# Operator overlap at three seams of a Mamba-plus-FFN layer: earlier tile loads, split row buffers, a pause in the gating, a longer lag in paired rows

## The edit

- The buffers are laid out again, so that tile slots 60 to 63 lie in a place that is free once the scan is done. Five of the eight groups' loads can be issued before FFN1 ends, and group 5 whole at FFN1's last slab; group 6 follows at FFN1's end, and group 7 right behind the store of the last row of a, ahead of the rows of s, m*s and x.
- The weight slab of row 1 waits for group 6, and the first loads of y and gate for group 7.
- s and m*s have buffers of their own per half, and those of the second half are loaded three rows earlier.
- Gating runs in rows 2 to 13 and 18 to 27; it was in rows 0 to 21. The sums of its squares move from rows 24 and 25 to 28 and 29.
- Paired rows run 5 groups apart, not 4, in FFN2 and at out_proj's start; the store of the first of two paired rows is issued after group 2, not 3.
- The last row of out_proj runs one block of 512 tokens after the other, each evicted when it is done.

```diff
-    slots = ([*range(16, 47), 0, 1, 2, 3, *range(6, 16), *range(47, 64), 4, 5])
+    slots = [*range(16, 47), 60, 61, 62, 63, *range(0, 4), *range(6, 16), *range(47, 60), 4, 5]
     def place(s):
-        return 2048 * s if s < 47 else 113728 + 2048 * (s - 47)
+        return 2048 * s if s < 47 else 113728 + 2048 * (s - 47) if s < 60 else 56384 + 2048 * s
...
-    w2slab = [V(97344, 64 * 128, BF16), V(148544, 64 * 128, BF16)]
-    r2 = [V(164928 + i * 4096, 1024, F32) for i in range(3)]
-    s1h, msh = V(177216, 1024, F32), V(181312, 1024, F32)
-    yacc = V(185408, L, F32)
-    ych = [V(193600 + i * 2048, 1024, BF16) for i in range(3)]
-    gch = [V(199744, 1024, BF16), V(201792, 1024, BF16), norm_slab[:, 0:1024]]
+    w2slab = [V(97344, 64 * 128, BF16), V(140352, 64 * 128, BF16)]
+    r2 = [V(156736 + i * 4096, 1024, F32) for i in range(3)]
+    s1h = [V(169024, 1024, F32), V(195648, 1024, F32)]
+    msh = [V(173120, 1024, F32), V(199744, 1024, F32)]
+    NG = 36
+    yacc = V(187456, L, F32)
+    ychs = [[V(o + i * 2048, 1024, BF16) for i in range(3)] for o in (195648, 169024)]
+    gch0 = [V(201792, 1024, BF16), V(175168, 1024, BF16)]
+    gch12 = [V(177216, 1024, BF16), norm_slab[:, 0:1024]]
     ysq = norm_slab[:, 1024:2048]
...
-    rch = [V(o, 2048, F32) for o in (164928, 173120, 156736)]
-    otmp = [V(181312, 512, F32), V(183360, 512, F32)]
+    woslab = [V(o, 32 * 128, BF16) for o in (169024, 97344, 105536, 140352)]
+    rch = [V(o, 2048, F32) for o in (156736, 195648, 148544)]
+    otmp = [V(164928, 512, F32), V(166976, 512, F32)]
...
+    def ych(n):
+        return ychs[n >= NG][n % 3]
+    def gch(n):
+        return gch0[n >= NG] if n % 3 == 0 else gch12[n % 3 - 1]
     def row2(u):
         return u if u < NK else u - 2 if u < NK + 2 else u - NK - 2
-    def pair(r):
+    def pair(r, lag):
         order = []
-        for t in range(12):
+        for t in range(8 + lag):
             if t < 8:
                 order.append((r, t))
-            if t >= 4:
-                order.append((r + 1, t - 4))
+            if t >= lag:
+                order.append((r + 1, t - lag))
         return order
     def alone(r):
         return [(r, j) for j in range(8)]
-    order2 = ([x for u in range(14) for x in alone(u)] + pair(14) + pair(16)
-              + [x for u in range(18, 30) for x in alone(u)] + pair(30))
-    order3 = pair(0) + [x for m in range(2, NK) for x in alone(m)]
+    order2 = ([x for u in range(14) for x in alone(u)] + pair(14, 5) + pair(16, 5)
+              + [x for u in range(18, 30) for x in alone(u)] + pair(30, 5))
+    def gate_items(u):
+        n = 3 * (u - 2) if u < 16 else 3 * (u - 6)
+        return range(n, min(n + 3, 64)) if 2 <= u < 14 or 18 <= u < 28 else range(0)
+    order3 = pair(0, 5) + [x for m in range(2, NK - 1) for x in alone(m)]
...
@@ -424,12 +440,13 @@
                     e.wait_ge(S[f"y_st{i}"], 16 * 16)
                 for j in range(4):
                     a_load(j, 0)
+                a_load(4, 0, runs[4][:2])
             if (m, tb) == (142, 0):
                 e.wait_ge(S["mmp"], U0 + d)
-                a_load(4, 0)
+                a_load(4, 0, runs[4][2:])
             if (m, tb) == (144, 0):
                 e.wait_ge(S["mmp"], U0 + d)
-                a_load(5, 0, runs[5][:1])
+                a_load(5, 0)
             for i in at(d, 4):
                 g, c = step(i)
                 if c % 2 == 1:
...
@@ -442,10 +459,10 @@
         e.wait_ge(S["mmp"], 4 * NT)
-        a_load(5, 0, runs[5][1:])
         a_load(6, 0)
         e.wait_ge(S["act"], 4 * 96)
         e.dma_start(out=a_s[63], in_=arow[1][:, :]).then_inc(S["row_st1"], 16)
+        a_load(7, 0)
         def x_rows(u):
...
@@ -456,9 +473,9 @@
         def ln_rows(half):
             t = slice(half * 1024, (half + 1) * 1024)
-            e.dma_start(out=s1h[:, :], in_=s_s[:, t].broadcast_to([128, 1024])
+            e.dma_start(out=s1h[half][:, :], in_=s_s[:, t].broadcast_to([128, 1024])
                         ).then_inc(S["s1_ld"], 16)
-            e.dma_start(out=msh[:, :], in_=ms_s[:, t].broadcast_to([128, 1024])
+            e.dma_start(out=msh[half][:, :], in_=ms_s[:, t].broadcast_to([128, 1024])
                         ).then_inc(S["ms_ld"], 16)
         def out1(u):
...
@@ -466,7 +483,9 @@
             e.wait_ge(S["ev2"], u + 1)
             e.dma_start(out=out1_s[m][:, half * 1024:(half + 1) * 1024],
                         in_=r2[u % 3][:, :]).then_inc(S[f"o1_st{u % 3}"], 16)
-            if u == NK - 1:
+            if u == NK - 3:
+                e.wait_ge(S["gated"], NG)
+                e.wait_ge(S["yg_st0"], 16 * (NG // 3))
                 ln_rows(1)
             if 1 <= u < 2 * NK - 2:
...
@@ -477,7 +496,6 @@
         ln_rows(0)
         for u in range(3):
             x_rows(u)
-        a_load(7, 0)
         for u in range(2 * NK):
             half = u // NK
             if u in (NK - 2, 2 * NK - 2):
@@ -496,7 +514,7 @@
                         for k, n in runs[j]:
                             e.dma_start(out=tiles(k, n), in_=yg_s[k:k + n].transpose([1, 0, 2])
                                         ).then_inc(S[f"t_ld{j}"], 16)
-                    if j == 3:
+                    if j == 2:
                         out1(u)
             else:
                 out1(u)
...
@@ -590,7 +608,7 @@
         ssd_done(e, S)
         for u in (*range(NK), *range(NK + 2, 2 * NK)):
             if u == 1:
-                e.wait_ge(S["mmp"], 4 * NT)
+                e.wait_ge(S["t_ld6"], 16 * len(runs[6]))
             if u >= 2:
                 e.wait_ge(S["mm2"], u - 1)
...
@@ -771,9 +789,9 @@
                 mm.then_inc(S["mm2"], 1)
             elif u % NK == NK - 1:
                 mm.then_inc(S["mm2_tail"], 1)
-            if j == 7 and u in (24, 25):
-                h = u - 24
+            if j == 7 and u in (28, 29):
...
@@ -803,6 +821,15 @@
                                   start=(k == 0), stop=(k == 31))
             if j == 7:
                 mm.then_inc(S["mm3"], 1)
+        m = NK - 1
+        e.wait_ge(S[f"wo_ld{m % 4}"], 16 * (m // 4 + 1))
+        e.wait_ge(S["oadd"], 4 * (m - 1))
+        for tb in range(4):
+            for k in range(32):
+                mm = e.matmul(pb[4 * ((m + 1) % 2) + tb], woslab[m % 4][:, k * 128:(k + 1) * 128],
+                              q4(tile64[2 * k + tb // 2], tb % 2), start=(k == 0), stop=(k == 31))
+            mm.then_inc(S["mm3"], 1)
...
@@ -999,33 +1026,45 @@
         for i in range(2):
             e.wait_ge(S[f"row_st{i}"], 16 * 48)
         def gate_load(n):
-            e.dma_start(out=gch[n % 3][:, :],
+            e.dma_start(out=gch(n)[:, :],
                         in_=gate_s[n // 2][:, (n % 2) * 1024:(n % 2) * 1024 + 1024]
                         ).then_inc(S[f"g_ld{n % 3}"], 16)
         def y_load(n):
-            e.dma_start(out=ych[n % 3][:, :],
+            e.dma_start(out=ych(n)[:, :],
                         in_=y_s[n // 2][:, (n % 2) * 1024:(n % 2) * 1024 + 1024]
                         ).then_inc(S[f"y_ld{n % 3}"], 16)
+        def gated_out(n):
+            e.wait_ge(S["gated"], n + 1)
+            e.dma_start(out=yg_s[n], in_=gch(n)[:, :]).then_inc(S[f"yg_st{n % 3}"], 16)
+        e.wait_ge(S["t_ld7"], 16 * len(runs[7]))
         for n in range(3):
             y_load(n)
             gate_load(n)
         for n in range(64):
+            if n == NG:
+                gated_out(n - 1)
+                e.wait_ge(S["res"], 2 * NK)
+                e.wait_ge(S["ev2"], NK + 1)
+                for q in range(n, n + 3):
+                    y_load(q)
+                    if q > n:
+                        e.wait_ge(S[f"yg_st{q % 3}"], 16 * (q // 3))
+                    gate_load(q)
             e.wait_ge(S[f"y_ld{n % 3}"], 16 * (n // 3 + 1))
             if n >= 1:
                 e.wait_ge(S["yacc"], n)
-            e.activation(ysq[:, :], ych[n % 3][:, :], AF.Square).then_inc(S["ysq"], 1)
-            if n >= 1:
-                e.wait_ge(S["gated"], n)
-                e.dma_start(out=yg_s[n - 1], in_=gch[(n - 1) % 3][:, :]
-                            ).then_inc(S[f"yg_st{(n - 1) % 3}"], 16)
-                if n + 2 < 64:
+            e.activation(ysq[:, :], ych(n)[:, :], AF.Square).then_inc(S["ysq"], 1)
+            if n >= 1 and n != NG:
+                gated_out(n - 1)
+                if n + 2 < NG or NG + 2 < n + 2 < 64:
                     y_load(n + 2)
                     e.wait_ge(S[f"yg_st{(n - 1) % 3}"], 16 * ((n - 1) // 3 + 1))
                     gate_load(n + 2)
-        e.wait_ge(S["gated"], 64)
-        e.dma_start(out=yg_s[63], in_=gch[0][:, :]).then_inc(S["yg_st0"], 16)
+        gated_out(63)
         for h in range(2):
             t = slice(h * 1024, (h + 1) * 1024)
...
@@ -1310,27 +1349,27 @@
             if u % NK == 0:
                 e.wait_ge(S["s1_ld"], 16 * (half + 1))
                 e.wait_ge(S["ms_ld"], 16 * (half + 1))
```

(41 more changed lines are left out.)

## The program it belongs to

```python
xn = layernorm(x)                                  # x: 8 x 2048 x 2048, one sequence per core
out = x + attn(xn) + ffn(xn)

def ffn(xn):                                       # W1: 8192 x 2048, W2: 2048 x 8192
    a = gelu(clip(round((xn @ W1.T) / 0.1), -32768, 32767) * 0.1)
    return a @ W2.T

def attn(xn):                                      # mamba2_forward
    proj = rmsnorm(xn, norm_w) @ in_proj_w.T       # X, dt, B, C, gate
    X, B, C = silu(rmsnorm(conv(...), conv_norm_w))
    Y = ssd_chunk_scan(X, A, B, C, 256)            # 2048 x 4096
    Y = rmsnorm(Y, out_norm_w) * silu(gate)
    return xn + Y @ out_proj_w.T
```

## Where the time went without the edit

| what | value |
|---|---|
| median of 3 runs (lowest to highest) | 3994.71 us (3891.25 to 4110.8) |
| the profiled execution's own time | 3892.57 us |
| span of its slowest core (core 1); fastest core | 3891.0 us; 3855.3 us |
| TensorE matmul busy, share of the span | 3678.6 us, 95% |
| TensorE busy and granted clock, 2500 to 2550 us | 27.43 of 50 us, 0.75 |
| the same, 2950 to 3000 us | 28.44 of 50 us, 0.76 |
| the same, 3400 to 3450 us | 39.72 of 50 us, 0.90 |
| DMA share and GB/s, 2850 to 2900 us / 2950 to 3000 us / 3300 to 3350 us | 0.83, 197 / 0.98, 300 / 0.52, 104 |
| after 3880 us: TensorE, VectorE busy | 1.99 us, 5.26 us in 8 operations |

### One profiled run, no edit

How to read it: one execution, slowest core, us unless ns; L and a number is a source line. 1 busy time by engine, 2 the same in 40 slices (tenths; PEclk the granted TensorE clock), 3 DMA queues, 4 the chain that set the end, 5 groups by cost and what they waited for, 6 DMA issues and landing times.

```text
span 3891.0 us, 53003 instructions; the slowest of 8 cores (3855.3 to 3891.0 us)
## 1 busy us (share of the span) xinstructions
PE 3678.6 (95%) x18888; PEld 1686.6 (43%) x18888; DVE 1867.6 (48%) x2427; ACT 1418.5 (36%) x1584; POOL 120.0 (3%) x238
## 2 busy tenths in 40 slices
PE   5799999998799999999999999799997999989999
PEld 2244444443444444444444444344443444434444
DVE  5577777773222566666666665343332331111212
ACT  3344334345455776766767765110010000000000
POOL 0000000000200000000000000000000000000000
PEclk7899999999999999999999999899998999999999
DMA  5143333234888555555555557788889885784441
GB/s 153 60 87 76 69 73 76 66 73 119 228 241 238 136 141 126 135 132 133 139 136 130 133 133 176 216 187 184 179 199 277 188 162 120 138 245 125 104 124 65
DMA packets 275522, 556.83 MB, mean 143 GB/s; under 512 B 66361, under 2 KB 132025, under 8 KB 267329
## 3 DMA queue, kind: packets, MB, share of 16 engines
q1 hardware_dynamic: 219730, 347.44, 29.1%
q0 software_dynamic: 27504, 155.46, 25.1%
q10 hardware_dynamic: 28032, 50.53, 4.2%
HBM read 535.50 MB, written 173.31 MB: 182 GB/s over the span
## 4 chain that ended last, share of the span: by engine, by line
PE 71%; DMA 16%; DVE 4%; SPq 4%; issue 2%; ACT 2%; ACTq 0%; DVEq 0%
PE pb L651 45%; PE pb L800 8%; DMA yg_s<-arena 7%; PE pb L768 5%; DMA yg_s<-norm_slab 4%; PE ps L768 3%; PE ps L800 3%; DMA xt_s<-arena 3%; SPq L363 2%; PE ps L705 1%; PE pb L718 1%; PE pb L737 1%; DVE arena L1088 1%; PE pb L729 1%; DMA arena<-a_s 1%
## 5 line engine op out<-in xcount | busy, mean ns | idle before, releaser
L651 PE MATMUL pb<-arena 128*128 128x512 bf16 (+1 forms) x9280 | 2069.5, 382 | 57.4 <-DVE arena L1092 36.0
L651 PEld LDWEIGHTS pb<-arena 128*128 128x128 bf16 (+1 forms) x9280 | 908.4, 98 | 1140.0 <-issue 92.0
L768 PE MATMUL pb<-arena 128*128 128x512 bf16 x2688 | 589.1, 381 | 24.7 <-DMA arena<-a_s 23.9
L768 PEld LDWEIGHTS pb<-arena 128*128 128x128 bf16 x2688 | 263.9, 98 | 347.8 <-issue 35.7
L800 PE MATMUL pb<-arena 128*128 128x512 bf16 x1536 | 379.6, 384 | 11.0 <-DMA arena<-yg_s 11.0
L768 PE MATMUL ps<-arena 128*128 128x512 bf16 x1408 | 311.7, 383 | 30.0 <-DMA arena<-a_s 26.2
L1135 DVE TENSOR_SCALAR arena<-pb 128x512 f32<-128x512 f32 x256 | 176.2, 688 | 297.6 <-PE pb L651 295.3
L1018 ACT ACTIVATE norm_slab<-arena 128x1024 bf16<-128x1024 bf16 x64 | 67.6, 1057 | 628.1 <-DMA yg_s<-arena 365.0
L1327 DVE TENSOR_TENSOR arena<-arena,norm_slab 128x1024 f32<-128x1024 f32 x64 | 78.3, 1223 | 377.2 <-ACT norm_slab L1018 376.7
L1131 DVE TENSOR_TENSOR arena<-pb,arena 128x512 f32<-128x512 f32 x128 | 87.8, 690 | 333.4 <-PE pb L651 318.9
L867 ACT ACTIVATE arena<-arena 128x2048 bf16<-128x2048 bf16 x48 | 91.7, 1910 | 407.5 <-DVE arena L1155 407.5
(11 more groups left out here) (137 smaller groups left out, 2749.5 us busy)
## 6 DMA issues: line engine op xcount, KB each, us to landing
arena<-w2t POOLq DMA_DIRECT2D x30, 2048.0 KB, 17.9
arena<-w_in POOLq DMA_DIRECT2D x80, 512.0 KB, 5.5
arena<-w1t POOLq DMA_DIRECT2D x64, 512.0 KB, 6.1
a_s<-arena SPq DMA_DIRECT2D x64, 512.0 KB, 4.6
arena<-es_s SPq DMA_DIRECT2D x120, 256.0 KB, 4.0
arena<-xt_s SPq DMA_DIRECT2D x128, 224.0 KB, 4.6
craw_s<-arena SPq DMA_DIRECT2D x48, 512.0 KB, 3.0
xt_s<-arena SPq DMA_DIRECT2D x128, 160.0 KB, 5.5
```

The lines of the kernel that those rows point to most:

```text
L651: mm = e.matmul(bank[0:w, :], wsl[m % NW][:, k * w:(k + 1) * w], q4(xn[k], tb), start=(k == 0), stop=(k == NK - 1))
L768: mm = e.matmul(pb[2 * (u % 3) + tb], w2slab[u % 2][:, k * 128:(k + 1) * 128], q4(tile64[k], tb), start=(k == 0), stop=(k == 63))
```

## A guess before measuring

TensorE was taken to bound the kernel, stopping at three seams for tiles not yet landed. The terms 27 + 23 - 3 + 4 = 51 us off 3891 gave about 3840; predicted 3838 us, between 3812 and 3882.

## Timing with the edit

New time over old: 0.9876, so faster.

| | us |
|---|---|
| the kernel before, the three executions that are compared | 3891.25, 3891.7, 3896.02 |
| the changed kernel, the two executions that are compared | 3840.79, 3848.33 |
| ratio, changed to before | 0.9876, 95% interval 0.9847 to 0.9904 |
| median of all six executions, changed / before | 4235.73 / 3945.36 |

The medians can't be compared with the other times, because in some executions of either kernel, four of the six of the changed one, the four cores of one die (cores 0 to 3 or 4 to 7) or of both run at a lower granted clock (0.81 to 0.93 of full speed in the changed kernel, against 0.98), and so of its profiled execution, 4108.07 us, only cores 0 to 3, at 0.98, are read here. The changed kernel is 1.2% faster, 48 us of some 3,890 (0.0124 x 3,890).

A forecast was written before the change was run, and what follows sets the result against it.

The forecast's parts named there:

- FFN1's end: First seam, groups 6 and 7 late: 27 of some 31 us back, 2 to 6 us left for the second weight slab.
- The half's change: Between the token halves: gating paused and second-half rows early, most of the 16 MB land in time, 23 us back.
- the small volume: When FFN1 ends only 4 MB remain to load, priced at 14 us at 300 GB/s plus the last row's store.
- the place ahead of the x, s, weight and gating traffic: After FFN1, the remaining 4 MB of tiles go before that traffic; part of the 27 us back there.
- Out_proj's start: Third seam: nothing leaves the queue, the first three groups come free one group (3.4 us) later, 3 us lost.
- The tail: Kernel's end: three of four blocks evicted under the matmuls, six of eight vector operations, 4 us back.

## Review

### Why the prediction was near in its sum and wrong in some of its terms

**The sum.** The forecast was 3838 us (its terms, 51 us off 3891, give 3840); 3840.79 and 3848.33 us were measured, a ratio of 0.9876 (0.9847 to 0.9904), about 48 us. Within 2% was right. The range, 3812 to 3882 us, holds both times, but the median of all six, 4235.73 us, lies outside it: the forecast counted from 3891 us, the lowest of the three times before, and had no term for what put the median of those at 3994.71 us. That the sum is so near is partly luck. Its terms were read from core 1, the slowest, and on core 1 the change gave more: from FFN2's first matmul to the end 1420.2 us before and 1360.0 after, 60 us. On cores 0 to 3 it gave 41 us on average (1402.9 to 1362.3). The kernel's time, that of the slowest core in each execution, moved by a number between the two.

**The main cause.** Two changes in when DMA traffic runs make most of the gain. With the gating's pause alone the kernel before took 0.9927 of its time (0.9883 to 0.9971), some 28 of the 48 us (11 to 46 by the interval). With the order of the loads at FFN1's end undone alone, the changed kernel took 0.9921 (0.9903 to 0.9940) instead of 0.9876 of the time before, some 17 us. These two intervals just touch, but in the profiles the cores lie apart: from FFN2's first matmul to out_proj's first, cores 0 to 3 took 937.1 us on average before and 898.9 after (896.5 to 900.4); the pause alone took it to 919.1, and undoing the order alone took the changed kernel back to 921.9 (918.3 to 929.2).

**The half's change: right mechanism, sized on one core.** The forecast said that the gating's transfers, 21.5% of the DMA engines there, keep the second half's tiles from landing in time, and that 23 us come back. The mechanism is shown from both sides: with the pause alone the wait of 8.8 to 26.3 us falls to 0 on five of eight cores (0.4, 7.1 and 12.2 us on the others), and with 27 transfers of the gating's size put back into the pause of the changed kernel it returns, at 19.9 to 41.0 us. The size was read from core 1, which waited 23.9 us and lost about 30 with weights and clock. On that core all of it came back; but on cores 0, 2 and 3 the wait had been 9.1 to 12.9 us, so there was less to win. The slowest core's time moves by less than the worst core's waits, since another core becomes the slowest. The Trainium skill, "DMA: Bandwidth & Descriptors", section "Queues, rings and completion order", says that a DMA engine takes turns between the queues that have work. The traces don't show the turns, but fit them: on core 1 the queue with the tiles moved 22 MB in 120 us beside either 2.3 or 8.0 MB of the gating's, and its tiles were late only with the 8.0.

**FFN1's end: the step that failed.** Of a's eight groups of tiles two, 4 MB, are left to load when FFN1 ends, and the last, group 7, is wanted 24 us into FFN2. The forecast priced this as 14 us for the 4 MB at 300 GB/s plus a store, in time therefore, so that 27 of 31 us come back and what is left is a wait for the second weight slab. That price was wrong. What sets the time is a chain: the store of a's last row must land before group 7 may be loaded. On core 1 the store took 9.2 us, where 4.6 is the median of such stores in the profile before, and group 7 took 21.4 us from its issue on, where its 2 MB at 300 GB/s would take 7, with the weight slab and the rows behind it already moving. The chain took 30.7 us from the store's issue, 1.0 us into FFN2, and so TensorE waited 7.3 us for group 7 (6.8 to 7.3 on cores 0 to 3) and not at all for the weight slab. With the clock, core 1 got back about 22 us of 31 (26.2 of idle time to 7.3, and one slowed group in place of two), not 27.

Of the two reasons that the forecast gave, the small volume and the place ahead of the x, s, weight and gating traffic, the second carries most of the gain. With group 5 loaded late again, 2 MB more after FFN1's end, the wait on cores 0 to 3 was 10.5 to 14.4 us, not 25, and the ratio, 0.9874 (0.9811 to 0.9937), could not be told from the change's. With group 7 put back behind the rows of s, m*s and x, and the weights and gating let in early, the wait was 21.8 to 25.0 although the early loads were kept; on core 1 the chain took 48.0 us, after 52.3 before. With the weights and gating let in early but group 7 ahead of the rows, it took 33.3 us and the wait was 8.5 to 11.0, so the place of group 7 alone is worth 14.7 us of the chain.

**Out_proj's start: right.** The forecast was 3 us lost by the longer lag. With a lag of 4 in the changed kernel, out_proj to the end took 459.1 us on cores 0 to 3 instead of 463.4, and the waits at its start were 7.2 to 10.5 instead of 11.6 to 13.3. FFN2 took as long with either lag (899.3 and 898.9), so the longer lag gave nothing that these runs show; the ratio, 0.9876 with both, does not resolve 4 us.

**The tail: right.** From the last matmul's end to the end of the span core 1 took 9.0 us before and 4.8 after; the forecast was 4 us less.

**Not tried alone** are the earlier rows of s and m*s with their buffers of their own. They are not needed for the half's change, since the pause without them ends the wait on most cores, and they don't suffice, since the wait returns with the traffic although they are kept.

### What to carry to other kernels

Where tiles are late at a seam, look for the last tile's chain (store, landing, load) and at what is issued on its own queue between its links, before counting the bytes that are left: here moving one load ahead of five others took the chain from 48.0 to 33.3 us, and loading 2 MB earlier took some 5 us off the wait. Work in the background should be stopped where a burst of loads sets the pace, even where its average share is small: here that gave some 28 us. Read a wait on all cores before adding it to the time of the slowest.

### What the runs showed that was not expected

Holding back the second weight slab until group 6 has landed, and the gating's first loads until group 7 has, mostly moves a delay. With both let in early, the store of 0.5 MB landed in 19.8 us on core 1 instead of 9.2, but group 7 behind it in 13.4 us instead of 21.4; the two together took 33.3 us instead of 30.7. In the first case the slab (fp32 in memory, 4 MB) was issued 2.2 us before the store, in the second 0.8 us before group 7, so in both the transfer beside it is the one that is slow. That the slab and not the gating's loads does it is likely but not shown, since one run let both in.

Much the same traffic cost more in the changed kernel (19.9 to 41.0 us of waits at the half's change, at 20.7% of the engines on core 1) than in the kernel before (8.8 to 26.3, at 21.5%). No run separates why.
